# Softmax weights and second-norm tokens transposed by DMA, low-rank products in one freed bank

## The edit

The 64 transposes of `alpha` chunks and the 16 of `xn2` leave TensorE, with ScalarE's copies of them. SyncE issues for each chunk of `alpha` a transposing DMA from SBUF to SBUF, once the chunk is rescaled and the value product before has read the same chunk of `alphaT`; these issues stand among those of the weight loads on the one queue. The value product signals after each quarter. The tokens of the second norm are stored to HBM as they are, and a block of 512 of them is loaded back by one transposing DMA instead of four plain ones. The low-rank products go to `pTf`, the bank that `pT` had, one half tile (128x512) in each of 10 slots, the last two behind the first two quarters of the value product. `qbf` has three buffers instead of two, the third in the place of `h2T`. VectorE's work after the slots is reordered to fit. The diff, cut:

```diff
 def halves_in(i, s):
 
-    first = (0, 1, 2, 4, 5, 7, 8, 10, 10)
     qs = quants_at(i)
-    return range(2 * qs[0] + first[s], 2 * qs[0] + min(first[s + 1], 2 * len(qs))) if qs else range(0)
+    return range(2 * qs[0] + s, 2 * qs[0] + s + 1) if s < 2 * len(qs) else range(0)
...
+        for c in range(4):
+            sync_alphaT(e, 0, c)
+        for i in range(17):
+            for u in range(ring_base(i), ring_after(i)):
+                sync_unit(e, u)
+            after = range(ring_after(i), ring_base(i + 1))
+            for u in after[0:2]:
+                sync_unit(e, u)
+            for c in range(4):
+                if i + 1 < NQ:
+                    sync_alphaT(e, i + 1, c)
+                for u in after[(2, 2, 4, 5)[c]:(2, 4, 5, 6)[c]]:
+                    sync_unit(e, u)
+            if i == 14:
+                e.wait_ge(sem["hs"], 64)
+                load_h2(e, 0)
         for u in range(NUNITS - 3, NUNITS):
             wait_unit_done(e, u)
             sync_store(e, u)
         e.wait_ge(sem["op"], 32)
         load_wfc(e, 3)
-        e.wait_ge(sem["pv"], 16)
-        for v in range(2):
-            e.wait_ge(sem["qst%d" % v], 16 * 32)
+        e.wait_ge(sem["pv"], 64)
+        for v in range(3):
+            e.wait_ge(sem["qst%d" % v], 16 * len(range(v, 64, 3)))
...
+    def sync_alphaT(e, i, c):
+        e.wait_ge(sem["rs"], 4 * i + c + 1)
+        if i:
+            e.wait_ge(sem["pv"], 4 * (i - 1) + c + 1)
+        e.dma_start_transpose(out=alphaT[:, c * 1024:(c + 1) * 1024]
+                              .rearrange("p (j q) -> p j q", q=128),
+                              in_=alpha[:, c * 1024:(c + 1) * 1024]) \
+            .then_inc(sem["aT%d" % c], 16)
+
     def load_h2(e, tb):
-        for tt in range(4):
-            e.dma_start(out=h2[tb % 2].rearrange("p (f c) -> p f c", c=512)
-                        [:, :, tt * 128:(tt + 1) * 128],
-                        in_=h2_hbm[4 * tb + tt].rearrange("p (f c) -> p f c", c=128)) \
-                .then_inc(sem["h2d%d" % (tb % 2) if tb else "h2p"], 16)
+        e.dma_start_transpose(out=h2[tb % 2].rearrange("p (f c) -> p f c", c=512),
+                              in_=h2_hbm[512 * tb:512 * (tb + 1), :]) \
+            .then_inc(sem["h2d%d" % (tb % 2)], 16)
...
-                e.wait_ge(sem["te"], tr_h2(i - 2) + 1)
-                e.dma_start(out=h2_hbm[i - 2], in_=h2T[:]).then_inc(sem["hs"], 16)
+                e.wait_ge(sem["n2"], i - 1)
+                e.dma_start(out=h2_hbm[(i - 2) * 128:(i - 1) * 128, :], in_=xn2[:]) \
+                    .then_inc(sem["hs"], 16)
...
+            vector_quant_slot(e, i, 8)
             if 1 <= i <= 16:
                 vector_norm2(e, i - 1)
-            for v, k in enumerate(amax_after(i)):
-                vector_amax(e, ring_after(i) + v, k)
+            vector_after(e, i, 0, 2)
+            vector_quant_slot(e, i, 9)
+            vector_after(e, i, 2, 6)
...
-                if k >= 2:
-                    e.wait_ge(sem["qst%d" % (k % 2)], 16 * (k // 2))
+                if k >= 3:
+                    e.wait_ge(sem["qst%d" % (k % 3)], 16 * (k // 3))
             e.wait_ge(sem["lm"], 2 * k + h + 1)
-            e.scalar_tensor_tensor(out=qbf[k % 2][:, h * 512:(h + 1) * 512],
+            e.scalar_tensor_tensor(out=qbf[k % 3][:, h * 512:(h + 1) * 512],
                                    in0=tile[:, h * 512:(h + 1) * 512], scalar=-MAGIC,
-                                   in1=pV[:, h * 512:(h + 1) * 512], op0=OP.add, op1=OP.add) \
+                                   in1=pTf[:], op0=OP.add, op1=OP.add) \
                 .then_inc(sem["lev"], 1)
...
-                if s == 0 and 2 <= i <= 17:
-                    scalar_h2T(e, i - 2)
-                if s % 2 == 1 and i < NQ:
-                    e.wait_ge(sem["tr"], tr_alpha(i, s // 2) + 1)
-                    if i:
-                        e.wait_ge(sem["pv"], i)
-                    e.activation(out=alphaT[:, s // 2 * 1024:(s // 2 + 1) * 1024], in_=pT[:],
-                                 func=AF.Copy).then_inc(sem["te"], 1)
...
-            e.wait_ge(sem["tr"], tr_alpha(i - 1, c) + 1)
+            e.wait_ge(sem["aT%d" % c], 16 * i)
...
-        if s == 0 and len(quants_at(i)):
-            e.wait_ge(sem["av"], i)
         for h2_ in halves_in(i, s):
             k, h = h2_ // 2, h2_ % 2
             if k % 8 == 0 and h == 0:
                 k0 = quants_at(i)[0]
                 e.wait_ge(sem["sd"], simple_base(i) + loras_to(k) - (loras_to(k0 - 1) if k0 else 0))
-            if k:
-                e.wait_ge(sem["lev"], 2 * k + h - 1)
-            e.matmul(out=pV[:, h * 512:(h + 1) * 512],
+            if h2_:
+                e.wait_ge(sem["lev"], h2_)
+            else:
+                e.wait_ge(sem["xe"], NT)
+            e.matmul(out=pTf[:],
                      lhsT=loraA[:, k % 8 * 128:(k % 8 + 1) * 128],
                      rhs=loraB[:, h * 512:(h + 1) * 512], start=True, stop=True) \
                 .then_inc(sem["lm"], 1)
-
-    def tensor_h2T(e, i):
-        e.wait_ge(sem["n2"], i + 1)
-        e.wait_ge(sem["te"], tr_h2(i))
-        for f in range(8):
-            k = e.transpose(out=pT[:, f * 128:(f + 1) * 128], in_=xn2[:, f * 128:(f + 1) * 128],
-                            identity=idb[:, :])
-        k.then_inc(sem["tr"], 1)
...
-        qs = quants_at(i)
-        if len(qs):
-            e.wait_ge(sem["lev"], 2 * qs[-1] + 2)
-        elif i:
+        if i:
             e.wait_ge(sem["av"], i)
-        for j in range(32):
-            if j % 8 == 0:
-                e.wait_ge(sem["te"], tr_alpha(i, j // 8) + 1)
-            for vc in range(2):
-                k = e.matmul(out=pV[:, vc * 512:(vc + 1) * 512],
-                             lhsT=alphaT[:, j * 128:(j + 1) * 128],
-                             rhs=xn_tm[:, j * 1024 + vc * 512:j * 1024 + (vc + 1) * 512],
-                             start=(j == 0), stop=(j == 31))
-        k.then_inc(sem["pv"], 1)
+        for c in range(4):
+            e.wait_ge(sem["aT%d" % c], 16 * (i + 1))
+            for j in range(8 * c, 8 * c + 8):
+                for vc in range(2):
+                    k = e.matmul(out=pV[:, vc * 512:(vc + 1) * 512],
+                                 lhsT=alphaT[:, j * 128:(j + 1) * 128],
+                                 rhs=xn_tm[:, j * 1024 + vc * 512:j * 1024 + (vc + 1) * 512],
+                                 start=(j == 0), stop=(j == 31))
+            k.then_inc(sem["pv"], 1)
+            if c < 2:
+                tensor_lora_slot(e, i, 8 + c)
```

More of the change, by code:

```diff
@@ L114, in ring_after @@
     return ring_base(i + 1) - len(amax_after(i)) - len(mods_at(i))
[L117 to L129, removed]
 def item_of(t):
@@ L190, in build @@
     q_hbm = dram("q_sc", [NQ, 128, D], BF16, "Internal")
-    h2_hbm = dram("h2_sc", [NQ, 128, D], BF16, "Internal")
+    h2_hbm = dram("h2_sc", [OWN, D], BF16, "Internal")
     wfcq_hbm = dram("wfcq_sc", [32, 128, D], BF16, "Internal")
@@ L238, in build @@
     qt = [sb(eA, "qt%d" % i, [128, 1024], BF16) for i in range(2)]
-    h2T = sb(eA, "h2T", [128, 1024], BF16)
+    qbf.append(sb(eA, "qbf2", [128, 1024], BF16))
     eA.close()
@@ L378, in sync_program @@
         e.dma_start(out=bpj_col[:], in_=bpj_in).then_inc(sem["ldb"], 16)
-        for u in range(NUNITS):
-            sync_unit(e, u)
+        for c in range(4):
[14 more added lines that the diff above has]
+                load_h2(e, 0)
         for u in range(NUNITS - 3, NUNITS):
@@ L410, in sync_store @@
         if k is not None:
-            e.dma_start(out=wfcq_hbm[k] if k < 32 else wpjq_hbm[k - 32], in_=qbf[k % 2][:]) \
-                .then_inc(sem["qst%d" % (k % 2)], 16)
+            e.dma_start(out=wfcq_hbm[k] if k < 32 else wpjq_hbm[k - 32], in_=qbf[k % 3][:]) \
+                .then_inc(sem["qst%d" % (k % 3)], 16)
     def sync_unit(e, u):
@@ L494, in gpsimd_program @@
                 e.dma_start(out=bfc_col[:], in_=bfc_in).then_inc(sem["ldf"], 16)
-                load_h2(e, 0)
-                for v in range(2):
-                    e.wait_ge(sem["qst%d" % v], 16 * 16)
+                for v in range(3):
+                    e.wait_ge(sem["qst%d" % v], 16 * len(range(v, 32, 3)))
                 for fq in range(3):
@@ L581, in vector_program @@
                 vector_rescale(e, i + 1)
+            vector_quant_slot(e, i, 8)
             if 1 <= i <= 16:
                 vector_norm2(e, i - 1)
-            for v, k in enumerate(amax_after(i)):
-                vector_amax(e, ring_after(i) + v, k)
+            vector_after(e, i, 0, 2)
+            vector_quant_slot(e, i, 9)
+            vector_after(e, i, 2, 6)
             if i == 8:
                 vector_amax_columns(e, 1)
-            for v, m in enumerate(mods_at(i)):
-                vector_unit_mod(e, ring_after(i) + v, m)
             if i == 3:
@@ L629, in vector_mod, with vector_after @@
                                op1=OP.mult, accum_out=modc[:, m:m + 1]).then_inc(sem[done], 1)
```

(21 more changed lines are left out.)

## What the kernel has to compute

```python
h = layernorm(x) * (1 + ca) + sa
x = x + ga * attn(h)          # e = q (k Wa^T)^T, alpha = softmax(e), out = alpha (v Wb^T)
h = layernorm(x) * (1 + cb) + sb
x = x + gb * ffn(h)
# ffn: h = gelu(qat_lora_linear(h, W_fc, b_fc, A_fc, B_fc)); h = qat_lora_linear(h, W_proj, ...)
# qat_lora_linear(x, W, b, A, B): x @ fake_quant(W).T + b + 2 * (x @ A.T) @ B.T
# fake_quant: scale = max|W| / 127, W rounded to whole multiples of scale
```

## The kernel as it stood

| | us |
|---|---|
| median of 3 runs | 1343.57 (1340.28 to 1345.78) |
| profiled execution, its own time | 1345.79 |
| its span, slowest core | 1344.2 |
| spans of the 8 cores | 1326.8 to 1344.2 |
| granted clock of the cores, mean | 0.960 to 0.966 |
| PE busy | 1197.6 (89%) |
| DVE busy | 594.6 (44%) |
| ACT busy | 468.4 (35%) |
| POOL busy | 142.1 (11%) |
| DMA packets moved | 218.03 MB, mean 162 GB/s |

### One profiled run, no edit

One profiled execution on the slowest core, in us unless ns is written; L12 is line 12 of the kernel. 1 busy time (PEld: TensorE's weight loads), 2 busy tenths in 40 slices (PEclk: granted clock), 3 DMA queues, 4 the chain that ended last, 5 costly groups with the idle time before them and its releaser, 6 DMA issues.

```text
span 1344.2 us, 17667 instructions; the slowest of 8 cores (1326.8 to 1344.2 us)
## 1 busy us (share of the span) xinstructions
PE 1197.6 (89%) x6024; PEld 565.2 (42%) x6144; DVE 594.6 (44%) x1000; ACT 468.4 (35%) x717; POOL 142.1 (11%) x162
## 2 busy tenths in 40 slices
PE   4977996979969888997899999598999999999998
PEld 1423443434434444443444444244444444444443
DVE  3476662746636756674566776331120030021002
ACT  0325674334524434433343444334104203401400
POOL 0000000001101100111011112411120011002000
PEclk9979997989989989998899999899999999999999
DMA  9977564567677676669676665946720041031001
GB/s 285 323 253 250 173 196 118 152 176 218 209 98 209 189 209 221 223 202 155 187 214 213 220 209 175 294 133 195 252 94 32 1 111 46 1 94 63 0 32 63
DMA packets 79799, 218.03 MB, mean 162 GB/s; under 512 B 20880, under 2 KB 20896, under 8 KB 79712
## 3 DMA queue, kind: packets, MB, share of 16 engines
q1 hardware_dynamic: 68528, 178.45, 44.7%
q0 software_dynamic: 11184, 38.44, 9.7%
HBM read 174.90 MB, written 41.96 MB: 161 GB/s over the span
## 4 chain that ended last, share of the span: by engine, by line
PE 58%; DMA 20%; DVE 11%; issue 5%; SPq 3%; ACT 1%; POOL 1%; DVEq 0%; POOLq 0%; ACTq 0%
PE pS L1161 14%; PE pS L1071 11%; PE pV L1184 7%; PE pV L1144 5%; PE pTf L1184 4%; PE pO L1184 4%; PE pO L1129 4%; PE pS L1054 3%; DMA wst<-wpj_in 3%; DMA wst<-wfc_in 3%; SPq L390 2%; DMA wst<-wmod_in 2%; DMA ringe<-waT_in 2%; DMA wfcq_sc<-qbf 2%; DMA ringe<-wv_in 2%
## 5 line engine op out<-in xcount | busy, mean ns | idle before, releaser
L1071 PE MATMUL pS<-xnT,qt 128*128 128x512 bf16 x990 | 246.0, 392 | 18.8 <-DMA qt<-q_sc 15.7
L1144 PE MATMUL pV<-xn_tm,alphaT 128*128 128x512 bf16 x1007 | 222.7, 379 | 1.0
L1161 PE MATMUL pS<-xnT 128*128 128x512 bf16 x751 | 169.9, 383 | 11.3 <-DMA xnT<-wfcq_sc 10.2
L1071 PEld LDWEIGHTS pS<-xnT,qt 128*128 128x128 bf16 x1024 | 100.0, 101 | 129.4 <-issue 32.8
L1144 PEld LDWEIGHTS pV<-xn_tm,alphaT 128*128 128x128 bf16 x1024 | 99.5, 98 | 117.3 <-issue 0.2
L617 DVE TENSOR_TENSOR outb<-pV,gbs_row 128x512 f32<-128x512 f32 x16 | 10.3, 685 | 283.3 <-PE pV L1184 283.3
L857 ACT ACTIVATE alphaT<-pT 128x1024 bf16<-128x1024 bf16 x64 | 66.0, 1031 | 182.1 <-PE pT L1108 182.1
L973 ACT ACTIVATE hidA<-pS,bfc_col,scol 128x512 bf16<-128x512 f32 x64 | 49.3, 784 | 217.8 <-PE pS L1161 217.8
L693 DVE TENSOR_REDUCE negm<-pS 128x1 f32<-128x1024 f32 x64 | 78.3, 1223 | 92.2 <-PE pS L1071 92.0
L1161 PEld LDWEIGHTS pS<-xnT 128*128 128x128 bf16 x768 | 75.4, 99 | 101.1 <-issue 14.1
L756 DVE SCALAR_TENSOR_TENSOR qbf<-wst,pV 128x512 bf16<-128x512 f32 x128 | 84.5, 683 | 56.0 <-PE pV L1088 33.7
(11 more groups left out here) (162 smaller groups left out, 1402.9 us busy)
## 6 DMA issues: line engine op xcount, KB each, us to landing
wst<-wfc_in SPq DMA_DIRECT2D x64, 512.0 KB, 5.6
wst<-wpj_in SPq DMA_DIRECT2D x64, 512.0 KB, 5.6
wst<-wmod_in SPq DMA_DIRECT2D x32, 512.0 KB, 5.9
ringw<-x_in SPq DMA_DIRECT2D x20, 512.0 KB, 5.6
x_t<-x_in POOLq DMA_DIRECT2D x16, 512.0 KB, 5.3
x_sc<-x_t POOLq DMA_DIRECT2D x16, 512.0 KB, 4.5
wfcq_sc<-qbf SPq DMA_DIRECT2D x32, 256.0 KB, 3.2
wpjq_sc<-qbf SPq DMA_DIRECT2D x32, 256.0 KB, 2.8
```

Source lines behind the costliest of these rows:

```text
L1071: k = e.matmul(out=pS[n % 2][:, s % 2 * 512:(s % 2 + 1) * 512], lhsT=qt[i % 2][:, f * 128:(f + 1) * 128], rhs=xnT[:, g * 4096 + f * 512:g ...
L1144: k = e.matmul(out=pV[:, vc * 512:(vc + 1) * 512], lhsT=alphaT[:, j * 128:(j + 1) * 128], rhs=xn_tm[:, j * 1024 + vc * 512:j * 1024 + (vc ...
L1161: i = e.matmul(out=fbank[n % 4], lhsT=wfc[oc // 8][:, ic * 1024 + oc % 8 * 128: ic * 1024 + (oc % 8 + 1) * 128], rhs=h2[tb % 2][:, ic * 51 ...
```

## Forecast, written ahead of the run

The prediction took TensorE to set the pace in the attention stage, DMA rings close behind. Of 49 us off PE about half would be lost to loads and full rings, some 24 us kept: 1344 - 24 = 1320 us, range 1285 to 1385.

## Measured

Slower: a run takes 7.9% more time than it did.

The changed kernel takes 1446.54 us (median of 4 runs, 1443.88 to 1455.12), the kernel before 1343.57 us: ratio 1.0791, 95% interval 1.0738 to 1.0844. It is 103 us slower.

The account below looks back on a forecast made before the run.

Parts of the forecast that it names:

- 49 us off PE, about half lost again to loads and full rings: Attention stage, the forecast's sum: 49 us less PE work, about half lost to loads and full rings, some 24 us kept.
- PE sets the pace, and 80 blocks of transposes are 49 us: Attention stage: TensorE, busy 86 and 92 of 100 us, is the bound; removing 80 blocks of eight transposes saves 49 us.
- ScalarE's copies matter little: Attention stage: ScalarE loses copies of about 1.02 us, which matters less because it waits for PE.
- The low-rank products get out of the way of the value product: Low-rank products, 30.7 us waiting for VectorE: one half per slot spreads them clear of the value product, with one bank.
- Four transposing DMAs cost 4 to 13 us of the rings a position: DMA rings, each position: four added 256 KB transposes cost 4 to 13 us, making the engines' 30 busy us 34 to 43.
- The way to slower that the prediction named: DMA rings: transposes well over 3.2 us each, say 6, make a position some 45 us and the kernel 1390 us.
- Loads behind the fourth transpose come late: Shared in-order queue: these loads start when the value product ends, need 5.6 us, and can delay the next position's low-rank product.

## Looking back

### Why the prediction was wrong

1320 us were forecast, 1285 to 1385; 1446.5 us were measured.

**The main cause.** In the stage in which the change acts PE waits for the stream of weight tiles (three buffers, one in-order queue, VectorE, stores), and the change makes that stream late in two ways. The transposing DMAs of alpha, with their waits, stand between its loads: with the low-rank products left as they were, the kernel with these DMAs takes 1.0697 of the time before, and 0.9969 without them (alpha then stays untransposed), so they cost 7.3 points (hundredths of the time before), 98 us of 1343. The low-rank products in one bank, with the fifth tile's halves behind quarters of the value product, are the second: without any DMA of alpha they lead from 0.9969 to 1.0418, 4.5 points, 60 us. Together the two cost 8.2 points, 110 us, less than their sum, since both hold back the same load, the third after the slots, which needs the buffer of the fifth tile. In the median it goes out 11.4 us into the value product with both, 11.4 us with the low-rank part alone, 9.5 us with the DMAs alone, and 1.2 us ahead of it with neither. The next position's first half tile is then written 11.7 us after the product's end instead of 4.8 us, PE stops for it (127 us of such waits against 55), and the granted clock is lower while PE stands idle more (0.92 to 0.93 against 0.96 in the mean).

**49 us off PE, about half lost again to loads and full rings.** Both terms of this sum failed: the relief was worth 4 us, and the loss, put at some 24 us, was 110 us. The loss decides the sign: an estimate with the full 49 us of relief, 1344 - 49 + 110 = 1405 us, still lies outside the range.

**PE sets the pace, and 80 blocks of transposes are 49 us.** This is the step behind the first term, and it failed. With the transposes off PE, no DMA of alpha and the low-rank part as before, the kernel took 1337.4 us against 1343.3, ratio 0.9969 with an interval that reaches 1.0002. The relief, with the third `qbf` and the new loads of the tokens that this run keeps, was worth 4 us by the ratio, 9 us at most by its interval. PE busy 86 to 92 of 100 us was taken for the bound, though its low-rank products waited for VectorE, and VectorE for loads. With less work of its own PE waited more: 73 us in front of low-rank products in that run, 55 us before. The size was off too: PE's busy time fell by 29 us and not by 49, partly because a block's 0.61 us overlap with the matmul behind it, which starts 0.45 us after the block's first (36 us for 80 blocks), and partly because the granted clock was a little lower (0.953 to 0.960 against 0.960 to 0.966).

**ScalarE's copies matter little.** Borne out as far as it was tested: its busy time fell from 468 to 392 us, and the kernel with neither the transposes nor these copies gained only the 0.3%. No run takes the copies away alone.

**The low-rank products get out of the way of the value product.** Wrong in sign. The single bank was named as a price, but it was not followed to its end: with one bank two halves in a slot are dear (with eight slots and one bank the kernel took 1.1151 of the time before, with two banks 1.0697), ten halves in slots of their own need ten slots, and the last two keep a weight buffer some 11 us into the value product.

**Four transposing DMAs cost 4 to 13 us of the rings a position.** Too low to be the whole price. Exchanged for plain copies of the same size, in the same place, they save 1.6 points (1.0791 to 1.0633); a transposing DMA keeps SyncE 1.52 us for its issue (median), a plain copy 0.47 us. From 430 to 830 us the DMA share rose only from 0.70 to 0.73 (from 240 to 430 us from 0.69 to 0.81), so full rings on average are not the explanation; it is when the loads go out and how long they take just then. The way to slower that the prediction named, 6 us for each transposing DMA until the rings set the pace at 45 us a position, has near the right times (5.7 us to landing, 46.5 us from one value product to the next) by luck: the rings are not full.

**Loads behind the fourth transpose come late.** Right, and under-sized: this and the rings together were booked as half of 49 us. It starts before the fourth transpose, already at the first, where SyncE waits for the rescaled chunk. With the third load put ahead of the transposes 1.5 points came back; with the transposes issued by ScalarE, which takes them out of the loads' queue, the kernel took 1.1077 of the time before, with the late fifth tile still in it. There the loads behind the fifth tile landed after 11.5 to 13.0 us, 6.3 to 8.0 us without DMAs of alpha, so transfers in flight together hold each other up as well, and the queue's order alone isn't the whole either.

**The first dense layer.** Not foreseen. The tokens' load stands behind the last transposes of alpha, and PE waits 32 us for it (10 us before, for weights); with the waits for alpha and no DMA of it, it was 29 us already. Loaded earlier it gave 0.6 points, as the weights then became the next to wait for.

**The start of the stream.** Not foreseen either. In the changed kernel:

```profile
240.38 5.41 SPq L425 DMA_TRANSPOSE alphaT<-alpha  x4
245.89 16.83 SPq L419 DMA_DIRECT2D wst<-wmod_in  x8
252.53 1.23 DVE L633 SCALAR_TENSOR_TENSOR wst<-wst,scb 128x1024 f32<-128x1024 f32 x1 [10.69 <-DMA wst<-wmod_in]
256.41 9.67 PE L1067 MATMUL pS<-xnT,qt 128*128 128x512 bf16 x32 [12.60 <-ACT alpha L934]
```

The four DMAs of the first query tile stand at the head of the queue and wait for its softmax weights, so the stream's first load goes out at 245.9 us, where it went out at 206.9 us before. VectorE, in order, stands 10.7 us for that load ahead of a maximum of scores, ScalarE's exponentials follow late, and PE waits for them, 23 us over the first positions. With no DMA of alpha the stream starts at 207.2 us and that wait is 2 us.

The Trainium skill's page "Advanced Engine Details and Errata", section "X-Bar Transpose (TRN2)", says that transposing DMAs are as fast as regular ones. The landing times agree (5.7 against 5.5 us for a plain copy of the same 256 KB). The sentence does not speak of the issue, which kept SyncE 1.52 us here against 0.47 us, and the kernel was 1.6 points slower with the transposing form.

**What stays open.** Of the 7.3 points that the DMAs of alpha cost with the low-rank part undone, 1.5 went with the third load and 0.6 with the tokens' load. With both moved the next position's first load still goes out 17.1 us after the start of the value product in the median, 12.8 us without DMAs of alpha, and PE still waits 19 us for exponentials, so loads that are still late are part of the other 5 points. How these 5 divide between those waits, the longer issue, transfers in each other's way and the lower clock was not separated. Nor was it how the 4.5 points of the low-rank part divide between the late fifth tile and the single bank by itself.

### What to carry to other kernels

Before taking work off the busiest engine, take it off without a replacement and time that: here the whole idea was worth 0.3%, and one run without the transposes would have said so. Where an in-order queue feeds a stream through few buffers, note when each buffer comes free against the long step that hides the loads; any wait put into that queue, and any work that keeps a buffer into that step, moves the whole stream, and PE pays in the next round. When undoing one part of a change brings back less than it should, undo both: causes that hold back the same event cover each other. And look at that event over all positions, not at one place in a timeline.

### What the runs showed of the hardware

A transposing DMA of 128x1024 bf16 from SBUF to SBUF makes about 1056 packets under 512 B (92432, less the 24848 of the run without them, over 64), lands after 5.7 us in the median (3.1 to 19.8) and takes 1.2 to 6.8 us of the issuing queue. The one of 512x1024 bf16 from HBM took 24.2 us of SyncE to issue beside 24 loads of 256 KB, and 5.7 us at the least. Issued from ScalarE, those of alpha landed after 8.3 us in the median (3.1 to 22.9), weight loads of 512 KB issued beside them after 11.5 to 13.0 us instead of 6.3 to 8.0 us, and the kernel was 2.9 points slower than with SyncE. Eight 128x128 transposes on PE show 0.61 us in the trace, and the next matmul starts 0.45 us after the first of them.
